# A transformer layer on one core: PSUM results of the block steps read by ScalarE and finished on GpSimd in place of VectorE

**Profile.** The page is one execution under the profiler, slowest core; times in us unless marked ns, Lnnn a source line. Parts: engine busy times, 40 slices in busy tenths (PEclk is TensorE's granted clock), DMA queues, the critical chain, the costliest instruction groups (busy, mean ns, idle before and its releaser), DMA issues.

```text
span 651.5 us, 13967 instructions
## 1 busy us (share of the span) xinstructions
PE 589.4 (90%) x5424; PEld 288.8 (44%) x5424; DVE 441.5 (68%) x756; ACT 358.3 (55%) x754; POOL 54.9 (8%) x85
## 2 busy tenths in 40 slices
PE   7786859988999998799999999999999999998977
PEld 4444535444445444344444444344444444443454
DVE  2573736878685778987887888777678877831145
ACT  1102323345544654366677677677767676767732
POOL 1000000301010101001001001001001010101042
PEclk7886759998999999799999999999999999998999
DMA  6726735333262611010010010010010000000010
GB/s 192 161 87 88 225 86 158 123 88 90 65 185 40 116 32 36 1 44 2 10 36 3 10 36 2 2 43 3 3 44 2 18 1 19 2 13 7 9 34 32
DMA packets 22911, 34.99 MB, mean 54 GB/s; under 512 B 3800, under 2 KB 10840, under 8 KB 22712
## 3 DMA queue, kind: packets, MB, share of 16 engines
q1 hardware_dynamic: 20940, 31.73, 18.3%
q10 hardware_dynamic: 1908, 2.38, 2.1%
HBM read 23.34 MB, written 11.80 MB: 54 GB/s over the span
## 4 chain that ended last, share of the span: by engine, by line
PE 61%; DVE 13%; ACT 3%; issue 2%; POOL 2%; DVEq 0%; ACTq 0%
PE bank L1116 18%; PE bank L1096 12%; PE bank L1069 9%; DVE part_max L878 8%; PE bank L1176 4%; PE bank L1194 4%; PE bank L1091 3%; ACT probs L754 2%; PE bank L1150 2%; PE bank L1065 2%; PE bank L1132 1%; PE bank L1166 1%; PE bank L1187 1%; PE bank L1040 1%; PE bank L1030 1%
## 5 line engine op out<-in xcount | busy, mean ns | idle before, releaser
L754 ACT ACTIVATE probs<-bank 128x512 f32<-128x512 f32 (+1 forms) x576 | 297.5, 573 | 155.4 <-PE bank L1096 145.8
L878 DVE TENSOR_REDUCE part_max<-bank 128x2 f32<-128x1024 f32 (+3 forms) x302 | 315.8, 1069 | 93.6 <-PE bank L1069 91.8
L1116 PE MATMUL bank<-probs,vt 128*17 128x256 f32 (+1 forms) x2432 | 177.6, 370 | 2.5 <-ACT yT_sb L777 2.4
L1096 PE MATMUL bank<-qaug,kaug 54*128 54x512 f32 (+3 forms) x640 | 147.8, 463 | 2.5 <-DVE part_max L878 1.4
L1069 PE MATMUL bank<-kaug,qaug 52*128 52x512 f32 (+3 forms) x640 | 134.3, 424 | 15.4 <-DMA qaug<-qk_parts 6.7
L1096 PEld LDWEIGHTS bank<-qaug,kaug 54*128 54x128 f32 x640 | 62.9, 191 | 70.9 <-issue 41.0
L1069 PEld LDWEIGHTS bank<-kaug,qaug 52*128 52x128 f32 x640 | 65.6, 195 | 29.5 <-issue 11.6
L1116 PEld LDWEIGHTS bank<-probs,vt 128*17 128x17 f32 x2432 | 42.5, 96 | 74.7 <-issue 52.5
L1091 PE MATMUL bank<-halves_sb 64*128 64x128 bf16 x512 | 38.3, 229 | 12.9 <-DMA qaug<-shift_rows 7.0
L1065 PE MATMUL bank<-halves_sb 64*128 64x128 bf16 x512 | 38.8, 230 | 10.3 <-DVE part_max L878 7.0
L1091 PEld LDWEIGHTS bank<-halves_sb 64*128 64x128 bf16 x512 | 15.5, 97 | 51.8 <-issue 23.9
(11 more groups left out here) (124 smaller groups left out, 426.8 us busy)
## 6 DMA issues: line engine op xcount, KB each, us to landing
qk_parts<-stage SPq DMA_DIRECT2D x16, 512.0 KB, 3.3
kaug<-qk_parts SPq DMA_DIRECT2D x42, 128.0 KB, 4.0
qaug<-qk_parts SPq DMA_DIRECT2D x72, 64.0 KB
work_sb<-x SPq DMA_DIRECT2D x14, 128.0 KB, 2.2
out<-work_sb SPq DMA_DIRECT2D x14, 128.0 KB, 1.8
xin<-x SPq DMA_DIRECT2D x3, 512.0 KB, 4.2
vt<-wmod SPq DMA_DIRECT2D x2, 512.0 KB, 4.3
wqkv_sb<-wqkv SPq DMA_DIRECT2D x1, 768.0 KB, 7.7
```

Source lines behind the costliest of these rows:

```text
L754: act.activation(probs[:, at + par, 0:w], bank[:, BANK["scores", m + par, 0], 0:w], ACT.Exp, scale=SCALE).then_inc(exp_done, 1)
L878: ins = dve.tensor_reduce(part_max[:, n % 2, :, SUBS * pr + s, c], bank[:, first:first + 2, 0:w], AX.X, ALU.max)
L1096: ins = pe.matmul(bank[:, BANK[name, m + par, 0], col:col + w], kaug[rows, 2 * g + pr, TOK * kb:TOK * (kb + 1)], qaug[rows, 2 * g + pr, TO ...
L1116: ins = pe.matmul(bank[32 * hh:32 * hh + VC, ACC, query:query + w], vt[:, kb, GROUP * g + hh, :], probs[:, GROUP * (chunk % RING_CHUNKS) + ...
```

**Old kernel.**

| | before |
|---|---|
| median of 3 runs | 652.07 us (648.71 to 656.3) |
| profiled execution: its time, its span | 653.26 us, 651.5 us |
| PE busy | 589.4 us (90%) |
| DVE busy | 441.5 us (68%) |
| ACT busy | 358.3 us (55%) |
| POOL busy | 54.9 us (8%) |
| DVE part_max from PSUM (the scan maxima), 302 instructions | 315.8 us |
| ACT probs from PSUM (the exponentials), 576 instructions | 297.5 us |
| chain of waits that ended last: PE, DVE, ACT, POOL | 61%, 13%, 3%, 2% |

**Computes.**

```python
h = _layernorm(x) * (1 + ca) + sa
q, k, v = split(h @ W_qkv)                      # 16 heads of 16
attn = softmax(q @ k.T / 4 + alibi + causal)    # [16, 2048, 2048]
x = x + ga * ((attn @ v) @ W_o)
h = _layernorm(x) * (1 + cb) + sb
scores = softmax(h @ G); w = top-2 of scores, the rest 0
gated = silu(h @ gate_w.T) * (h @ up_w.T)       # 8 experts of 32
x = x + gb * (sum over experts of w * (gated @ down_w) + w * ((h @ lora_A) @ lora_B))
```

**Patch.** ScalarE copies four kinds of results out of PSUM that VectorE read in place before: the transposed y with its sums ("y out of bank"), the output projection ("x1 out of bank"), the down projection ("down out"), and q and k of tiles 2 and 3 ("qk out"). The bank then counts as free after the copy. GpSimd does the arithmetic on the copies in SBUF: the y product, the two residual sums, the splits and the normalisation of tiles 2 and 3, and three small steps. VectorE keeps the reciprocal of the sums, the statistics and the maxima. A split is four GpSimd passes instead of two VectorE passes, since it finds the high part by a multiplication and two sums instead of a bit mask. The four last blocks and tiles 0 and 1 stay as they were. The slots are redrawn: a block takes 21 slots instead of 19, and the projection's steps are three slots apart instead of two; the planner's assumed costs change with it, and so the banks.

```diff
-FFN_SLOTS = [("xd", 0), ("yq", 0), ("y", 1), ("yT", 2), ("yT out", 3), ("proj", 4), ("x1", 5), ("rstd2", 5),
-             ("hT", 7), ("hT out", 8), ("route", 9), ("route out", 10), ("gate", 10), ("route max", 11),
-             ("tanh", 11), ("gated", 11), ("route exp", 12), ("select", 13), ("weigh", 13), ("gT", 15),
-             ("gT out", 16), ("down", 17), ("out", 18)]
-FFN_LENGTH = 19
+FFN_SLOTS = [("xd", 0), ("yq", 0), ("y out of bank", 1), ("y sums", 1), ("y", 1), ("yT", 3), ("yT out", 4), ("proj", 5),
+             ("x1 out of bank", 6), ("x1 sum", 6), ("x1", 7), ("rstd2", 7), ("hT", 9), ("hT out", 10), ("route", 11),
+             ("route out", 12), ("gate", 12), ("route max", 13), ("tanh", 13), ("gated", 13), ("route exp", 14),
+             ("select", 15), ("weigh", 15), ("gT", 17), ("gT out", 18), ("down", 19), ("down out", 20), ("out", 20)]
+FFN_LENGTH = 21
...
+LATE = 2
...
-            steps += [("qk", j, k), ("split", j, k + 1), ("store", j, k + 1)]
+            steps += [("qk", j, k), ("qk out", j, k + 1), ("split", j, k + 1), ("store", j, k + 1)]
...
-PROJECTION_AT, PROJECTION_STEP = {2: 8, 3: slots_before(4) + 8}, 2
+PROJECTION_AT, PROJECTION_STEP = {2: 8, 3: slots_before(4) + 8}, 3
...
+        def y_raw(ws):
+
+            return ws.g[:, 0:HEADS * VC].rearrange("p (h d) -> p h d", d=VC)
...
+            links = [0]
+
+            def link(ins):
+
+                links[0] += 1
+                ins.then_inc(pool_own, 1)
+                pool.wait_ge(pool_own, links[0])
...
+                elif name == "ln apply" and n >= LATE:
+                    pool.wait_ge(rstd1, n + 1)
+                    for s in range(SUBS):
+                        pool.tensor_scalar(xin[:, n % 2, s, :], xin[:, n % 2, s, :], mv1[:, n % 2, s, 0:1],
+                                           rs1[:, n % 2, s:s + 1], ALU.subtract, ALU.mult).then_inc(n1, 1)
...
+                elif name == "split" and n >= LATE:
+
+                    i = 2 * CH * n + a
+                    high, low = stage[:, i % STAGE, 0, :], stage[:, i % STAGE, 1, :]
+                    both = xin[:, n % 2, 0:2, :].rearrange("p s d -> p (s d)")
+                    pool.wait_ge(qk_copied, 2 * CH * (n - LATE) + a + 1)
+                    link(pool.tensor_scalar(high, low, float(-HIGH_BITS), None, ALU.mult))
+                    link(pool.tensor_tensor(both, low, high, ALU.add))
+                    link(pool.tensor_tensor(high, both, high, ALU.subtract))
+                    pool.tensor_tensor(low, low, high, ALU.subtract).then_inc(qk_split, 1)
+                elif name == "y" and n < TAIL:
+                    ws = ws_of(n)
+                    pool.wait_ge(y_sums, n + 1)
+                    pool.tensor_tensor(ws.yn.rearrange("p (h d) -> p h d", d=HD), y_raw(ws)[:, :, 0:HD],
+                                       ws.rden.unsqueeze(2).broadcast_to((128, HEADS, HD)),
+                                       ALU.mult).then_inc(y_ready, 1)
+                elif name == "x1 sum" and n < TAIL:
+                    ws = ws_of(n)
+                    pool.wait_ge(xd_in[ws_at(n)], 16 * uses_of(n))
+                    pool.wait_ge(x1_copied, n + 1)
+                    pool.tensor_tensor(ws.xd, ws.yn, ws.xd, ALU.add).then_inc(x1_sum, 1)
+                elif name == "out" and n < TAIL:
+                    ws = ws_of(n)
+                    pool.wait_ge(down_copied, n + 1)
+                    pool.tensor_tensor(ws.res, ws.res, ws.xd, ALU.add).then_inc(res_ready, 1)
                 elif name == "rstd2":
                     ws = ws_of(n)
                     pool.wait_ge(x1_var, n + 1)
+                    if n < TAIL:
+                        link(pool.tensor_scalar(ws.ve, ws.mv[:, 1:2], EPS, None, ALU.add))
                     pool.tensor_tensor(ws.rstd, ws.ve, minus_half[:, 0:1], ALU.pow).then_inc(rstd2, 1)
                     pool.wait_ge(rstd2, n + 1)
                     pool.tensor_scalar(ws.yn, ws.xd, ws.mv[:, 0:1], ws.rstd,
...
+                    if n < TAIL:
+                        link(pool.tensor_tensor(ws.wexp[:, 0, :], ws.e16[:, 0:EXPERTS], ws.left[:, 0:EXPERTS],
+                                                ALU.subtract))
+                        link(pool.tensor_scalar(ws.wexp[:, 1, :], ws.wexp[:, 0, :], ws.rsm[:, 2:3], None, ALU.mult))
...
+                elif name == "qk out":
+                    i = 2 * CH * n + a
+                    act.wait_ge(qk_psum, i + 1)
+                    act.wait_ge(stored[i % STAGE], 16 * (i // STAGE))
+                    act.activation(stage[:, i % STAGE, 1, :], bank_of("qk", n, a), ACT.Copy).then_inc(qk_copied, 1)
...
+                elif name == "y out of bank" and n < TAIL:
+                    act.wait_ge(yq_psum, n + 1)
+                    if ws_before(n) >= 0:
+                        act.wait_ge(res_out[ws_at(n)], 16 * uses_of(ws_before(n)))
+                    act.activation(y_raw(ws_of(n)), bank_of("yq", n).rearrange("p (h d) -> p h d", d=32)[:, :, 0:VC],
+                                   ACT.Copy).then_inc(y_copied, 1)
+                elif name == "x1 out of bank" and n < TAIL:
+                    act.wait_ge(proj_psum, n + 1)
+                    act.activation(ws_of(n).yn, bank_of("proj", n)[:, 0:DM], ACT.Copy).then_inc(x1_copied, 1)
+                elif name == "down out" and n < TAIL:
+                    act.wait_ge(down_psum, n + 1)
+                    act.activation(ws_of(n).res, bank_of("down", n)[:, 0:DM], ACT.Copy).then_inc(down_copied, 1)
...
-                elif name == "ln apply":
+                elif name == "ln apply" and n < LATE:
...
-                elif name == "split":
+                elif name == "split" and n < LATE:
...
-                elif name == "y":
+                elif name == "y sums" and n < TAIL:
+                    ws = ws_of(n)
+                    dve.wait_ge(y_copied, n + 1)
+                    dve.reciprocal(ws.rden, y_raw(ws)[:, :, HD]).then_inc(y_sums, 1)
+                elif name == "y" and n >= TAIL:
...
                 elif name == "x1":
                     ws = ws_of(n)
-                    dve.wait_ge(xd_in[ws_at(n)], 16 * uses_of(n))
-                    dve.wait_ge(proj_psum, n + 1)
-                    dve.tensor_tensor(ws.xd, bank_of("proj", n)[:, 0:DM], ws.xd, ALU.add).then_inc(x1_sum, 1)
+                    if n >= TAIL:
+                        dve.wait_ge(xd_in[ws_at(n)], 16 * uses_of(n))
+                        dve.wait_ge(proj_psum, n + 1)
+                        dve.tensor_tensor(ws.xd, bank_of("proj", n)[:, 0:DM], ws.xd, ALU.add).then_inc(x1_sum, 1)
                     dve.wait_ge(x1_sum, n + 1)
                     link(dve.bn_stats(ws.stats, ws.xd))
-                    link(dve.bn_aggr(ws.mv, ws.stats))
-                    dve.tensor_scalar(ws.ve, ws.mv[:, 1:2], EPS, None, ALU.add).then_inc(x1_var, 1)
+                    if n < TAIL:
+                        dve.bn_aggr(ws.mv, ws.stats).then_inc(x1_var, 1)
+                    else:
+                        link(dve.bn_aggr(ws.mv, ws.stats))
+                        dve.tensor_scalar(ws.ve, ws.mv[:, 1:2], EPS, None, ALU.add).then_inc(x1_var, 1)
...
-                    link(dve.match_replace(out=ws.left, in_to_replace=ws.top2,
-                                           in_values=ws.e16, imm_value=0.0))
-                    link(dve.tensor_tensor(ws.wexp[:, 0, :], ws.e16[:, 0:EXPERTS], ws.left[:, 0:EXPERTS],
-                                           ALU.subtract))
-                    dve.tensor_scalar(ws.wexp[:, 1, :], ws.wexp[:, 0, :], ws.rsm[:, 2:3], None,
-                                      ALU.mult).then_inc(selected, 1)
+                    ins = dve.match_replace(out=ws.left, in_to_replace=ws.top2, in_values=ws.e16, imm_value=0.0)
+                    if n >= TAIL:
+                        link(ins)
+                        link(dve.tensor_tensor(ws.wexp[:, 0, :], ws.e16[:, 0:EXPERTS], ws.left[:, 0:EXPERTS],
+                                               ALU.subtract))
+                        ins = dve.tensor_scalar(ws.wexp[:, 1, :], ws.wexp[:, 0, :], ws.rsm[:, 2:3], None, ALU.mult)
+                    ins.then_inc(selected, 1)
...
-                elif name == "out":
+                elif name == "out" and n >= TAIL:
...
+                elif user == "qk" and i >= LATE:
+                    pe.wait_ge(qk_copied, 2 * CH * (i - LATE) + b + 1)
                 elif user == "qk":
                     pe.wait_ge(qk_split, 2 * CH * i + b + 1)
                 elif user == "v":
                     pe.wait_ge(v_out, 2 * i + b + 1)
                 elif user == "yq":
-                    pe.wait_ge(y_ready, i + 1)
+                    pe.wait_ge(y_copied, i + 1)
                 elif user == "yT":
                     pe.wait_ge(yT_ready, i + 1)
                 elif user == "proj":
-                    pe.wait_ge(x1_sum, i + 1)
+                    pe.wait_ge(x1_copied, i + 1)
...
-                    pe.wait_ge(res_ready, i + 1)
```

(25 more changed lines are left out.)

**Outcome.** The kernel now needs 0.73% more time.

The change makes the kernel a little slower: median 658.73 us (654.05 to 666.81, 20 runs) against 656.12 us for the kernel before (20 runs beside it). The ratio is 1.0073, with a 95% interval of 1.0047 to 1.0100. Ratios here compare runs without the slow ones, so they are not the quotients of the medians, and the profile shown here is of a slow run, whose sums are no measure of the loss.

The account below looks back on a forecast made before the run. TensorE was taken to bound the kernel, held up by VectorE from 120 to 300 us. Gains of 6.5 and about 3 us, less 2 us for the relay, took 7.5 us off 652, to about 644.5 us; range 633 to 657.

Parts of the forecast that it names:

- the splits (11 us): Eight splits: two VectorE passes of 0.69 us in each go to GpSimd, taking 11 us from VectorE.
- The way to a slower end: GpSimd splits near 6 us delay y products and normalisations, 2 us lost per half the blocks; near 660 us; slower by over 1% 0.17.
- The relief of VectorE: VectorE loses 15 us in twelve blocks, 11 us in eight splits, plus normalisation and small steps; 35 us estimated.
- 6.5 us of waits for the maxima: Scans' matmuls, mostly 120 to 300 us: two thirds of 9.8 us waiting for VectorE to release banks comes back.
- 3 us of other idle time: TensorE's remaining idle time: about 3 us comes back, since block steps no longer delay the maxima.
- The longer relay of the block steps: In each block, copy, reciprocal and product replace one engine's chain; 2 us set against the gain.

**Why the prediction was wrong.**

The forecast was 644.5 us, 7.5 us less than the 652 us before, with a range of 633 to 657 us; measured were 658.73 us, a ratio of 1.0073 to the kernel before. Part of the distance is the baseline, which took 656.12 us in the runs beside it: as a ratio the range's upper end is 1.0076 (657 over 652). That the measured ratio lies just below it is no merit of the argument, which forecast a gain of 1.1% where there is a loss of 0.7%.

**The main cause.** The change joins a part that gains and a part that loses more. With the block steps moved alone (y product, residual sums and their copies out of PSUM) the kernel took 0.9942 of the time before (648.84 against 652.6 us). With the steps of tiles 2 and 3 moved alone (splits, normalisation, wider spacing) it took 1.0140 (659.06 us). The piece of the loss that is shown is the normalisation of tile 3 on GpSimd: with it alone put back on VectorE the whole change took 0.9992 (650.66 us), clear of the 1.0073 with it. GpSimd needs 4.85 us for its four passes, 1.22 us each where VectorE took 0.41 us. TensorE, which works through its list in order, came to the tile's transposes and stood 2.9 to 3.2 us for it in each of the three runs in which the tile's input was not late too. With the normalisation alone added to the block steps the stand was 2.9 us, and with it back on VectorE there was none for it. A stretch at a lower clock followed the stand: a mean of 0.62 over 3.3 us with the normalisation alone added, 0.52 over 6.7 us in the whole change with the load put earlier.

**The step that failed.** The forecast took the splits (11 us) and the normalisation of tiles 2 and 3 as relief of VectorE alone and gave them no cost on TensorE's path. Moved alone these steps cost 1.4%. The way to a slower end that I named had the right engine (GpSimd), with y products and normalisations that reach TensorE late and a split near 6 us (measured 1.50 + 1.28 + 1.28 + 1.28 = 5.3 us). But I looked for the damage in half of the twelve blocks and at the key loads, ending near 660 us. In the whole change most of it lay at the start of tile 3's projection: with the load of tile 3 earlier, slots 24 to 42 took 46.9 us against 39.9 with the block steps alone, 7.0 of 11 us between the two traces in front of slot 84.

There GpSimd's price can come in two ways: directly, as the normalisation that TensorE waits for, and by way of SyncE's queue. In the changed kernel the load of tile 3's input stands behind stores that wait for GpSimd's last splits of tile 2 and was issued at 152.8 us, against 143.9 us before; VectorE waited 3.3 us for it and TensorE 2.7 us for VectorE. With that load put ahead of the stores the time was still 1.0053: the wait for VectorE was gone, and the one for the normalisation grew from 1.0 to 3.2 us in its place. Taking away the late load alone therefore gave little that is clear of the intervals, and taking away the slow normalisation alone removed the loss, though it did not bring the whole gain of the block steps.

**The relief of VectorE.** I set 35 us off its busy time; it fell by 33.6 us (441.5 to 407.9). That step was right.

**What the relief is worth.** I bounded the gain by TensorE's idle time, and counted 6.5 us of waits for the maxima and 3 us of other idle time, 7.5 us after the cost of the relay. The block steps alone gave 0.58%, 3.8 us of 652, so the direction was right and the size double. The sum of TensorE's waits for the maxima over the span hardly moved: 17.3 us before, 16.4 us after, 17.7 us with the block steps alone. Behind slot 84, where no projection is left, every kernel with moved block steps takes 322.0 to 322.3 us and both with the old ones 325.1 to 325.4 us. Of that difference only half, 1.5 us, is idle time. The rest is matmuls that ran faster: both kernels with the old block steps have a stand of 1.26 us near the end of the attention and 3.4 us at half the clock right behind it, and none of the six with the moved ones runs below full clock there. So idle time was not the bound that I took it for.

**The longer relay of the block steps.** I set 2 us. TensorE's waits for block buffers grew from 5.0 us (GpSimd 3.9, VectorE 1.1) to 6.8 us (GpSimd 3.8, VectorE 1.9, ScalarE 1.1) with the block steps alone. That term was right.

**The clock.** I left it out. In the profile after, TensorE is 46.2 us busy between slots 24 and 42 against 38.6 us before (379 and 371 matmuls), while its idle time differs by 1.3 us only (5.3 against 4.0). So in that execution most of the 8.9 us lost there are matmuls at 1.2 GHz, in the 17 us behind the stand for the maxima. The Trainium skill, page "TensorE: Matmul & The Clock Gate", Part 1, says that the lower clock is the default and that activity releases the engine from it. The trace agrees in part: the clock fell behind the stand, from 0.98 up to 163.3 us to 0.51 in the 17.1 us after it, but it stayed there although TensorE was busy for 16.08 of those 17.1 us. How much of it recurs in every execution stays open: the stand for the normalisation cost 1.3 us of slower matmuls where the normalisation alone was added to the block steps.

**What stays open.** The spacing alone, added to the block steps, gave 0.9965, and the splits with spacing and late load about 0.5% on top of the block steps; neither is clear of the intervals, and the two were not parted further. The normalisation added to the block steps gave about 0.5%, and taken out of the whole change about 0.8%, so the pieces do not simply add; how the 1.3% between the block steps alone and the whole change divides is not settled.

**What to carry to other kernels.**

In this kernel an engine with time to spare was free only for work that nobody waited for soon. Before a step is moved to a slower engine, ask which in-order list comes to its result, and how many slots later; here four passes grew from 1.6 to 4.9 us while the step that reads them stayed one slot behind, and the block steps, which got two slots more, lost little by the same move. When a change joins several moves, time each by itself: here one was worth 0.6% and the other cost 1.4%, and only their sum was seen.

**What the runs showed of the hardware.**

GpSimd's pass with one tensor input and two scalars per partition (256 columns, 1.22 us) is slower than its pass with two tensor inputs (0.73 us), the other way round from what I would have guessed. VectorE's passes of the same size take 0.41 us for the first (3.0 times faster) and 0.42 us for the second (1.7 times, though there one of VectorE's inputs lay in PSUM). The Trainium skill, page "GPSIMD Engine Reference", section 3, gives for a sum of two tensors over 2048 columns 1.96 times VectorE's time; the 1.7 is near that, and the section has no figure for the pass that is 3.0 times slower.

A stand of TensorE of about 3 us was followed by a stretch at the lower clock, of 3 to 17 us, in four traces: the whole change, the same with the load earlier, the normalisation with the block steps, and the tile steps alone (2.95 us, then 3.4 us). The length of the stand does not settle it. In the kernel before 2.41 us were followed by 3.4 us at the lower clock and so were 1.26 us near the end of the attention, while with the block steps alone a stand of 1.88 us was followed by none.
